# Constant products in TensorE's routing gap, and the second group's routing reordered, in a slot-attention and Switch-FFN kernel

## The chip, the cores and the metric

The kernel runs on one core of one Trainium2 chip. The metric is the device time in microseconds from launch to end, of which the median of several runs is taken. The core's engines run their own instruction streams side by side and wait for each other by semaphores: TensorE (PE, matrix products, which also does transposes), VectorE (DVE), ScalarE (ACT), GpSimd (POOL) and SyncE (SP, which issues most transfers). PE writes its results to eight banks of PSUM, from which ACT and DVE copy them.

## The reference

Four sequences of 512 tokens with 128 features pass two layers:

```python
x = x + slot_attention(layernorm(x), ctx, ...)     # 3 rounds of attention and a GRU cell
x = x + switch_ffn(layernorm(x), Wg, W1, W2)

def switch_ffn(t, Wg, W1, W2):                     # 8 experts, capacity 512/8 = 64 slots
    gates = softmax(t @ Wg)                        # logits and gates per token
    mask = one_hot(argmax(gates))                  # one expert per token
    gate = sum(gates * mask)
    pos = cumsum(mask, axis=tokens) * mask - mask  # place of a token in its expert's queue
    dispatch = mask * (pos < 64) * one_hot(pos, 64)
    expert_in = einsum("bnd,bnec->becd", t, dispatch)
    h = gelu(einsum("becd,edh->bech", expert_in, W1))      # 128 -> 512
    out = einsum("bech,ehd->becd", h, W2)                  # 512 -> 128
    return einsum("becd,bnec->bnd", out, dispatch * gate)
```

## The kernel before

The four sequences (batches 0 to 3) form two groups of two. The attention rounds of the two groups are interleaved, and the last half round is that of group 1, so the Switch layer of group 0 starts while group 1's GRU ends. The order of the work on each engine is written out by hand; a wait on a semaphore stands ahead of each step.

The Switch layer of a group goes through these steps on PE: `x2_back(b)` transposes the residual back to tokens; `logits(b)` makes the router's products; `positions(g)` counts the tokens ahead in an expert's queue by products with ones and a triangle; `dispatch(b)` gathers the tokens into expert slots by a product with a one-hot matrix, first with the high part of the normalized input (`x_hi`), then with the remainder (`x_lo`), 8 products of 512 columns per batch. Between these, DVE makes the statistics (`x2_stats`), the choice (`choose`), the slot of each token (`place`) and the one-hot matrix (`dispatch_hot`), and ACT the normalization (`x2_norm`), `x_high` and the copy of the dispatched tokens (`dispatched_out`).

The expert work comes in eight steps of two experts each, steps 0 to 3 for group 0 and 4 to 7 for group 1. `up(s)` makes 16 products with W1, `gelu(s)` on ACT the activation, `down(s)` 32 products with W2. For group 0, `y_out(s)` copies the result, SP stores it to a scratch table in DRAM, and after the fourth store GpSimd gathers each token's row (`fetch_rows`, eight indirect transfers; the row fetch below). For group 1 the result is split into high and low parts (`y_high` on ACT, `y_low` on DVE) and brought back to tokens on PE (`combine`), with one-hot matrices made from the slot numbers that `slot_rows(b)` spreads over partitions and `rows_out(b)` copies. `back(b)` transposes at the end, `gated_rows` and `gated_out` on DVE multiply by the gate and add the residual, and SP stores the output.

The second group's routing is woven between the first group's expert steps. `keep_clock(n)` issues n products of a matrix of ones with 512 columns, whose results nobody reads; it stands at the kernel's start.

Of the kernel before, what the change touches and what calls it, by code (L numbers as in the profile page):

```python
# [5 lines left out]
def slot_attention_and_switch_ffn(  # L6
# [25 lines left out]
    ACT = mybir.ActivationFunctionType  # L32
    AX = mybir.AxisListType.X

    P = 128
    B, N, D = x.shape
# [6 lines left out]
    BG = B // NG  # L43
# [19 lines left out]
    with ctx:  # L63
        def sb(name, shape, dt=f32):
            return ctx.enter_context(nc.sbuf_tensor(name, shape, dt))

        def sem(name):
            return ctx.enter_context(nc.semaphore(name))

        def sems(name, n):  # L70
# [33 lines left out]
        ones_b = sb("ones_b", [P, P], bf16)  # L104
# [70 lines left out]
        srow = q_b  # L175
# [8 lines left out]
        bank = [ps[:, i, :] for i in range(8)]  # L184
# [6 lines left out]
        acc_bank = [bank[4], bank[5]]  # L191
        back2_bank = [bank[4], bank[5], bank[0], bank[1]]
        choice_bank = [bank[6], bank[0]]
        row_bank = [bank[4], bank[5], bank[0], bank[1]]
        disp_bank = [bank[2], bank[3], bank[0], bank[1]]
        x_bank = [bank[6], bank[7], bank[2], bank[3]]
        late_x_bank = [bank[1], bank[0]]
# [27 lines left out]
        x2T, x2P, x2st, x2mv, x2rs, x2nm, x2ln, x2c, xhi, xlv = (  # L225
            sem(n) for n in ("x2T", "x2P", "x2st", "x2mv", "x2rs", "x2nm", "x2ln", "x2c", "xhi", "xlv"))
# [131 lines left out]
        def _(act):  # L358
# [82 lines left out]
            def x2_out(b):  # L441

                cs = slice(b * C, (b + 1) * C)
                act.wait_ge(x2P, b + 1)
                nc.scalar.activation(x2_tok[:, cs, :], back2_bank[b][:, :].rearrange("p (c d) -> p c d", d=D),
                                     ACT.Copy).then_inc(x2c, 1)
# [19 lines left out]
            def dispatched_out(b):  # L466

                act.wait_ge(xeP, b + 1)
                nc.scalar.activation(xe[:, :, b, :], disp_bank[b][:, :].rearrange("p (e c) -> p e c", c=CAP),  # L469
                                     ACT.Copy).then_inc(xeC, 1)  # L470

            def rows_out(b):

                act.wait_ge(srP, b - BG + 1)
                nc.scalar.activation(srow[:, b, :], row_bank[b][:, :], ACT.Copy).then_inc(srC, 1)

            def gelu_table():

# [54 lines left out]
            def gelu(s):  # L533
                if s == 1:
                    act.wait_ge(x2T, B)
                if s >= 2:
                    act.wait_ge(yP, s - 1)
                for e in range(2):
                    act.wait_ge(hidP, 2 * s + e + 1)
                    nc.scalar.activation(hid[s % 2][:, e, :, :],  # L540
                                         hid_bank[e][:, :].rearrange("p (j s) -> p j s", j=J),
                                         ACT.Gelu_apprx_tanh).then_inc(hidC, 1)

            def y_out(s):
                act.wait_ge(yP, s + 1)
                nc.scalar.activation(y_sb[:, s, :, :],
                                     y_bank[s % 2][:, 0:BG * D].rearrange("p (b d) -> p b d", d=D),
                                     ACT.Copy).then_inc(ysb, 1)
# [9 lines left out]
            def summed_out(b):  # L558
                act.wait_ge(accD, b - BG + 1)
                nc.scalar.activation(oT[:, b, :], acc_bank[b % BG][:, :], ACT.Copy).then_inc(oTs, 1)  # L560

            gelu(0)
            x2_out(2)
            x2_out(3)
            gelu(1)
            y_out(0)
# [4 lines left out]
            x_high(3)  # L571
            y_out(1)
            gelu(3)
            dispatched_out(2)
            y_out(2)
            dispatched_out(3)
            y_out(3)
            rows_out(2)
            rows_out(3)
            gelu(4)  # L580
# [9 lines left out]
            for c in range(C):  # L590
                n = (B - 1) * C + c
# [379 lines left out]
        def _(pe):  # L971
            mm = nc.tensor.matmul
            tr = nc.tensor.transpose

            def keep_clock(n):

                for _ in range(n):
                    mm(bank[2][:, 0:N], ones_b[:, :], ones_b[:, 0:1].broadcast_to([P, N]), start=True, stop=True)

            pe.wait_ge(dve_set, 2)  # L980
            keep_clock(7)
# [2 lines left out]
            def x_T(b):  # L984
                pe.wait_ge(x_in[b], 16)
                if b == 2:
                    pe.wait_ge(S[1]["n"], BG * ITERS)
                to = x_bank[b] if b < 2 else late_x_bank[b - 2]
                for c in range(C):
                    last = tr(to[:, c * P:(c + 1) * P], x_tok[:, b * C + c, :], ident[:, :])  # L990
                last.then_inc(xTp, 1)
# [161 lines left out]
            def x2_back(b):  # L1153

                if b < 2:
                    pe.wait_ge(S[1]["tz"], BG * ITERS)
                pe.wait_ge(x2T, b + 1)
                for c in range(C):
                    last = tr(back2_bank[b][:, c * P:(c + 1) * P], xT[:, b, c * P:(c + 1) * P], ident[:, :])
                last.then_inc(x2P, 1)  # L1160
# [13 lines left out]
            def positions(g):  # L1174

                pe.wait_ge(mk, g + 1)
                to = choice_bank[g][:, 0:CG * E].rearrange("p (b c) -> p b c", b=BG)
                of = mask[:, g * CG:(g + 1) * CG, :].rearrange("p (b c) e -> p b (c e)", b=BG)

                for k in range(1, C):  # L1180
                    mm(to[:, :, k * E:C * E], ones_b[:, :], of[:, :, 0:(C - k) * E], start=(k == 1),
                       stop=False, skip_group_check=True)
                mm(to, tri[:, :], of, start=False, stop=True, skip_group_check=True).then_inc(posP, 1)

            def slot_rows(b):

                g = b // BG
                pe.wait_ge(pl, 6 * g + 6)
                pe.wait_ge(xeC, B)
                for c in range(C):  # L1190
                    last = mm(row_bank[b][:, c * P:(c + 1) * P],
                              slot_r[:, b * C + c:b * C + c + 1].broadcast_to([P, P]),
                              ident_r[:, :], start=True, stop=True)
                last.then_inc(srP, 1)

            def dispatch(b):

                if b < BG:
                    pe.wait_ge(S[1]["n"], BG * ITERS)
                else:  # L1200
                    pe.wait_ge(x2c, B)
                for part in (x_hi, x_lo):
                    pe.wait_ge(xhi if part is x_hi else xlv, b + 1)
                    for c in range(C):
                        if part is x_hi:
                            pe.wait_ge(dsp, b * C + c + 1)
                        last = mm(disp_bank[b][:, :], part[:, b * C + c, :], disp[:, b % 2, c, :],  # L1207
                                  start=(c == 0 and part is x_hi), stop=(c == C - 1 and part is x_lo))
                last.then_inc(xeP, 1)
# [59 lines left out]
            logits(1)  # L1269
            x_T(2)  # L1270
            x_T(3)
            positions(0)
            dispatch(0)
            dispatch(1)

            def up(s):
                g, k = divmod(s, NP)
                for e in range(2):
                    ex_ = 2 * k + e
                    n = 2 * s + e  # L1280
                    if n >= 2:
                        pe.wait_ge(hidC, n - 1)
                    rhs = xe[:, ex_, BG * g:BG * (g + 1), :].rearrange("p b c -> p (b c)")
                    for j in range(J):
                        last = mm(hid_bank[e][:, j * BG * CAP:(j + 1) * BG * CAP],  # L1285
                                  W1_t[:, ex_, j * P:(j + 1) * P], rhs, start=True, stop=True)
                    last.then_inc(hidP, 1)

            def down(s):
                k = s % NP  # L1290
                pe.wait_ge(hidC, 2 * (s + 1))
                if s >= NP + 2:
                    pe.wait_ge(yl, s - NP - 1)
                elif s >= 2:
                    pe.wait_ge(ysb, s - 1)
                for i in range(BG):
                    for j in range(J):
                        for e in range(2):
                            last = mm(y_bank[s % 2][e * CAP:(e + 1) * CAP, i * D:(i + 1) * D],  # L1299
                                      hid[s % 2][:, e, j, i * CAP:(i + 1) * CAP], W2_t[:, 2 * k + e, j, :],  # L1300
                                      start=(j == 0), stop=(j == J - 1))
                last.then_inc(yP, 1)
# [24 lines left out]

            pe.wait_ge(w1_in, 16)
            pe.wait_ge(w2_in, 16)
            pe.wait_ge(xeC, BG)  # L1330
            up(0)
            x2_back(2)
            x2_back(3)
            up(1)
            logits(2)
            logits(3)
            down(0)
            up(2)
            positions(1)
            down(1)  # L1340
            up(3)
            dispatch(2)
            down(2)
            dispatch(3)
            down(3)
            slot_rows(2)
            slot_rows(3)
            up(4)
            up(5)
            down(4)  # L1350
# [35 lines left out]
```

## Time and profile before

| | |
|---|---|
| median of 3 runs | 149.27 us (149.03 to 149.75) |
| the profiled execution's own time | 149.79 us |
| its span, first to last instruction | 148.1 us |
| PE busy | 127.5 us, 86% |
| DVE busy | 95.1 us, 64% |
| ACT busy | 81.0 us, 55% |
| GpSimd busy | 33.7 us, 23% |
| mean granted TensorE clock | 0.951 |

All times in the rows below are microseconds from the start of that span, unless marked ns. A row of a timeline is a run of equal instructions: start, duration, engine, line, operation, result and operands, count, and in brackets the idle time ahead with what ended it. [...] The end of a product is modelled, and consecutive products overlap.

### The profile page before, as it was taken

What the parts mean: (1) busy time and instruction counts of PE and PEld (TensorE: products, weight loads), DVE (VectorE), ACT (ScalarE), POOL (GpSimd) and SP (SyncE); (2) the same over time, 40 slices, a digit from 0 to 9 for tenths busy, and PEclk for the clock granted to TensorE, in tenths of its full rate; (3) what the DMA queues carried; (4) which work ended last, traced back from release to release, by engine and by line L of the source; (5) the groups of instructions that cost most, each with busy time, mean ns of one, the idle gap of its engine ahead of it and who ended that gap; (6) DMA issues with size and microseconds to landing.
All of it is one profiled execution on the core that took longest, in us unless ns stands there. A gap on an engine that the chain in (4) does not pass through costs nothing.

```text
span 148.1 us, 2726 instructions
## 1 busy us (share of the span) xinstructions
PE 127.5 (86%) x1016; PEld 92.2 (62%) x1016; DVE 95.1 (64%) x305; ACT 81.0 (55%) x156; POOL 33.7 (23%) x54
## 2 busy tenths in 40 slices
PE   6759789899899899998978819799999999579960
PEld 2454366475475574754835717699988999469740
DVE  2893992399796996996998899744490040023751
ACT  1645672676747846866548679371972561313540
POOL 5670823100401304004000330015000047720000
PEclk9995999999999999999999965999999999959999
DMA  3989960000000000000000000000111011102024
GB/s 105 293 221 351 393 240 0 0 0 0 7 0 0 0 0 4 0 2 0 4 0 0 0 0 0 0 4 2 35 38 33 18 32 42 47 16 75 0 71 142
DMA packets 9197, 8.05 MB, mean 54 GB/s; under 512 B 601, under 2 KB 7028, under 8 KB 9184
## 3 DMA queue, kind: packets, MB, share of 16 engines
q1 hardware_dynamic: 8492, 7.28, 15.4%
q0 software_dynamic: 256, 0.40, 1.1%
q10 hardware_dynamic: 436, 0.20, 0.5%
q8 instruction: 8, 0.13, 0.4%
q14 instruction: 5, 0.04, 0.1%
HBM read 6.43 MB, written 1.57 MB: 54 GB/s over the span
## 4 chain that ended last, share of the span: by engine, by line
PE 69%; DVE 12%; ACT 9%; issue 4%; DMA 2%; POOL 2%; ACTq 0%; DVEq 0%
PE ps L1285 11%; PE ps L1299 11%; PE ps L1207 7%; PE ps L1106 7%; PE ps L1099 6%; PE ps L1133 6%; PE ps L1125 5%; ACT r_b L421 3%; PE ps L1311 3%; PE ps L1055 3%; DMA x_tok<-in_x_dram 2%; PE ps L1170 2%; DVE xn_tok L622 2%; PE ps L1065 2%; PE ps L1082 2%
## 5 line engine op out<-in xcount | busy, mean ns | idle before, releaser
L1285 PE MATMUL ps<-h,W_t 128*128 128x128 f32 x128 | 16.7, 287 | 0.8 <-ACT h L469 0.8
L1285 PEld LDWEIGHTS ps<-h,W_t 128*128 128x128 f32 x128 | 15.8, 200 | 1.9 <-issue 1.7
L1133 PE MATMUL ps<-attn,VW 32*128 32x256 f32 x144 | 12.9, 426 | 3.3 <-DVE ps L710 2.4
L428 ACT ACTIVATE ps<-ps,half_b 128x512 f32<-128x512 f32 x12 | 7.9, 662 | 13.6 <-PE ps L1106 13.6
L1125 PE MATMUL ps<-h,whhT 128*128 128x256 f32 x48 | 13.5, 403 | 0.0
L1106 PE MATMUL ps<-h,whhT 128*128 128x256 f32 x48 | 13.3, 398 | 0.0
L345 POOL DMA_INDIRECT y_tok<-y_rows,row_of x8 | 8.3, 1036 | 20.2 <-DMA y_rows<-y_sb 18.1
L710 DVE SCALAR_TENSOR_TENSOR ps<-r_b,ps 128x512 f32<-128x512 f32 x12 | 7.8, 693 | 7.7 <-ACT r_b L421 7.7
L1133 PEld LDWEIGHTS ps<-attn,VW 32*128 32x128 f32 x144 | 5.7, 182 | 10.2 <-DVE ps L710 4.8
L1099 PE MATMUL ps<-h,whhT 128*128 128x256 f32 x48 | 11.8, 384 | 0.0
L318 POOL TENSOR_SCALAR mse<-attn 128x8 f32<-128x8 f32 x6 | 1.2, 204 | 44.8 <-DVE attn L645 44.8
L910 DVE TENSOR_TENSOR y_lo<-ps,y_hi 128x256 fp32r<-128x256 f32 x4 | 1.7, 425 | 15.0 <-ACT y_hi L554 9.2
L1125 PEld LDWEIGHTS ps<-h,whhT 128*128 128x128 f32 x48 | 8.2, 189 | 4.3 <-ACT z_b L433 1.7
L421 ACT ACTIVATE r_b<-ps,half_b 128x512 f32<-128x512 f32 x12 | 7.6, 684 | 5.9 <-PE ps L1133 5.9
L1106 PEld LDWEIGHTS ps<-h,whhT 128*128 128x128 f32 x48 | 8.3, 190 | 2.8 <-issue 2.1
L321 POOL TENSOR_TENSOR rho<-mse,mhalf 128x8 f32<-128x8 f32 x6 | 9.8, 1639 | 0.5
L1099 PEld LDWEIGHTS ps<-h,whhT 128*128 128x128 f32 x48 | 8.5, 189 | 2.1 <-ACT n_b L439 0.8
L1299 PE MATMUL ps<-W_t,z_b 128*64 128x128 f32 x128 | 8.4, 276 | 1.4 <-issue 1.4
L433 ACT ACTIVATE z_b<-ps,half_b 128x512 f32<-128x512 f32 x12 | 7.6, 684 | 2.6 <-PE ps L1133 2.6
L717 DVE SCALAR_TENSOR_TENSOR d_b<-z_b,h 128x512 f32<-128x512 f32 x12 | 8.2, 692 | 0.9 <-ACT z_b L433 0.4
L1207 PE MATMUL ps<-disp,x_hi 128*128 128x512 f32 x16 | 6.0, 507 | 3.2 <-ACT x_hi L459 3.2
L1299 PEld LDWEIGHTS ps<-W_t,z_b 128*64 128x64 f32 x128 | 7.1, 136 | 2.6 <-issue 2.4
(168 smaller groups left out, 259.9 us busy)
## 6 DMA issues: line engine op xcount, KB each, us to landing
W_t<-in_L_ffn_W_dram SPq DMA_DIRECT2D x1, 2048.0 KB, 9.1
x_tok<-in_x_dram SPq DMA_DIRECT2D x4, 256.0 KB, 3.9
out_dram<-h SPq DMA_DIRECT2D x4, 256.0 KB, 2.3
y_rows<-y_sb SPq DMA_DIRECT2D x4, 128.0 KB, 1.8
n_b<-in_L_xattn_gru_whh_dram SPq DMA_DIRECT2D x1, 192.0 KB, 4.0
n_b<-in_L_xattn_gru_wih_dram SPq DMA_DIRECT2D x1, 192.0 KB, 3.5
y_tok<-y_rows,row_of POOLq DMA_INDIRECT x8
n_b<-in_ctx_dram ACTq DMA_DIRECT2D x1, 64.0 KB, 3.2
```

What stands on the lines that cost most here:

```text
L321: nc.gpsimd.tensor_tensor(rho[g][:, :], mse[g][:, :], mhalf[:, 0:NB], ALU.pow).then_inc(s["rho"], 1)
L345: nc.gpsimd.indirect_dma_start(out=y_tok[:, n, :], out_offset=None, in_=y_rows.ap(), in_offset=bass.IndirectOffsetOnAxis(ap=row_of[:, n:n ...
L421: nc.scalar.activation(halves(r_b[:, b, :]), RV[i], ACT.Tanh, bias=half_b[:, 0:1], scale=0.5).then_inc(s["tr"], 1)
L428: nc.scalar.activation(HV[i], HV[i], ACT.Identity, bias=half_b[:, 2:3]).then_inc(s["hb"], 1)
L717: v.scalar_tensor_tensor(out=d_b[:, b, :], in0=z_b[:, b, :], scalar=1.0, in1=h[:, b, :], op0=ALU.add, op1=ALU.mult).then_inc(s["zh"], 1)
L1099: mm(RV[i][:, hf, :], whhT[:, 0:P], h[:, b, hf * NH:(hf + 1) * NH], start=True, stop=False, skip_group_check=True)
L1106: last = mm(HV[i][:, hf, :], whhT[:, 2 * P:3 * P], h[:, b, hf * NH:(hf + 1) * NH], start=False, stop=False, skip_group_check=True)
L1125: mm(ZV[i][:, hf, :], whhT[:, P:2 * P], h[:, b, hf * NH:(hf + 1) * NH], start=True, stop=False, skip_group_check=True)
L1133: last = mm(to[:, hf, :], VW[b][p:p + M, gate * P:(gate + 1) * P], attn[g][p:p + M, :], start=False, stop=True, skip_group_check=True)
L1207: last = mm(disp_bank[b][:, :], part[:, b * C + c, :], disp[:, b % 2, c, :], start=(c == 0 and part is x_hi), stop=(c == C - 1 and part is ...
L1285: last = mm(hid_bank[e][:, j * BG * CAP:(j + 1) * BG * CAP], W1_t[:, ex_, j * P:(j + 1) * P], rhs, start=True, stop=True)
L1299: last = mm(y_bank[s % 2][e * CAP:(e + 1) * CAP, i * D:(i + 1) * D], hid[s % 2][:, e, j, i * CAP:(i + 1) * CAP], W2_t[:, 2 * k + e, j, :], ...
```

## The change

Three things change. `keep_clock` gets a bank to write to, and 14 of its products now stand on PE in the first group's routing, two ahead of `positions(0)` and twelve behind it, in bank 7. In the second group, `x2_back(2)` stands ahead of the first `up`, `positions(1)` one expert step earlier, and `down(2)`, `down(3)` ahead of the two dispatches, which form one block with the slot rows. The slot rows use two banks instead of four, and so wait for the copies of the first two residuals instead of the copies of the dispatched tokens; that wait now stands behind them. ACT's copies follow the same order.

```diff
-        row_bank = [bank[4], bank[5], bank[0], bank[1]]
+        row_bank = [bank[4], bank[5]]
...
-                nc.scalar.activation(srow[:, b, :], row_bank[b][:, :], ACT.Copy).then_inc(srC, 1)
+                nc.scalar.activation(srow[:, b, :], row_bank[b % BG][:, :], ACT.Copy).then_inc(srC, 1)
...
+            x2_out(2)
             gelu(0)
-            x2_out(2)
             x2_out(3)
...
             gelu(3)
+            y_out(2)
+            y_out(3)
             dispatched_out(2)
-            y_out(2)
             dispatched_out(3)
-            y_out(3)
             rows_out(2)
...
-            def keep_clock(n):
+            def keep_clock(n, to=2):
...
-                    mm(bank[2][:, 0:N], ones_b[:, :], ones_b[:, 0:1].broadcast_to([P, N]), start=True, stop=True)
+                    mm(bank[to][:, 0:N], ones_b[:, :], ones_b[:, 0:1].broadcast_to([P, N]), start=True, stop=True)
...
                 pe.wait_ge(pl, 6 * g + 6)
-                pe.wait_ge(xeC, B)
+                pe.wait_ge(x2c, BG)
                 for c in range(C):
-                    last = mm(row_bank[b][:, c * P:(c + 1) * P],
+                    last = mm(row_bank[b % BG][:, c * P:(c + 1) * P],
...
+            keep_clock(2, to=7)
             positions(0)
+            keep_clock(12, to=7)
             dispatch(0)
...
+            x2_back(2)
             pe.wait_ge(xeC, BG)
             up(0)
-            x2_back(2)
             x2_back(3)
             up(1)
             logits(2)
             logits(3)
             down(0)
+            positions(1)
             up(2)
-            positions(1)
             down(1)
             up(3)
+            down(2)
+            down(3)
             dispatch(2)
-            down(2)
             dispatch(3)
-            down(3)
             slot_rows(2)
             slot_rows(3)
+            pe.wait_ge(xeC, B)
             up(4)
```

On PE, from the transposes `x_T(2)` and `x_T(3)` (L990) over the positions (L1181, L1183) to batch 0's dispatch (L1207); the new rows are the constant products (L978):

```order
 L990 MATMUL ps<-ident,x_tok 128x128 x8
+L978 MATMUL ps<-ones_b 128x512 x2
 L1181 MATMUL ps<-mask,ones_b 128x2x24
 L1181 MATMUL ps<-mask,ones_b 128x2x16
 L1181 MATMUL ps<-mask,ones_b 128x2x8
 L1183 MATMUL ps<-mask,tri 128x64
+L978 MATMUL ps<-ones_b 128x512 x12
 L1207 MATMUL ps<-disp,x_hi 128x512 x4
```

The gap between the positions and the dispatch now holds twelve products, and two stand ahead of the positions. On PE again, the first expert steps behind the dispatches; L1285 (L1287 in the changed file) are the products of `up`, L1159 the transposes of `x2_back`, where each of `up`'s rows of 8 is one expert:

```order
-L1285 MATMUL ps<-h,W_t 128x128 x8
-L1159 MATMUL ps<-ident,xT 128x128 x8
-L1285 MATMUL ps<-h,W_t 128x128 x8
+L1159 MATMUL ps<-ident,xT 128x128 x4
+L1287 MATMUL ps<-h,W_t 128x128 x8
+L1159 MATMUL ps<-ident,xT 128x128 x4
+L1287 MATMUL ps<-h,W_t 128x128 x8
```

Batch 2's four transposes moved ahead of the first `up`; batch 3's stay between the first two. On PE at the end of group 0's expert steps, with L1299 (L1301) the products of `down`, L1207 the second group's dispatches and L1191 the slot rows:

```order
+L1301 MATMUL ps<-W_t,r_b 64x128 x16
+L1301 MATMUL ps<-W_t,z_b 64x128 x16
 L1207 MATMUL ps<-disp,x_hi 128x512 x4
 L1207 MATMUL ps<-disp,x_lo 128x512 x4
-L1299 MATMUL ps<-W_t,r_b 64x128 x16
 L1207 MATMUL ps<-disp,x_hi 128x512 x4
 L1207 MATMUL ps<-disp,x_lo 128x512 x4
-L1299 MATMUL ps<-W_t,z_b 64x128 x16
 L1191 MATMUL ps<-ident_r,slot_r 128x128 x8
```

`down(2)` and `down(3)` moved ahead of both dispatches, and the slot rows follow the dispatches directly. DVE's order is the same in both kernels.

## Rows read from the trace of the kernel before

**Rows 1.** The page's first section: busy time, share of the span, instructions.

```profile
PE 127.5 (86%) x1016; PEld 92.2 (62%) x1016; DVE 95.1 (64%) x305; ACT 81.0 (55%) x156; POOL 33.7 (23%) x54
```

**Rows 2.** The chain that ended last, from 90 us on: start, duration, what.

```profile
94.27 0.61 ACT h L469
...
95.01 2.02 PE ps L1285 x16
97.03 0.87 PE ps L1159 x8
...
112.99 2.04 PE ps L1207 x8
...
116.92 1.04 PE ps L1191 x8
...
121.70 1.90 PE ps L1299 x32
```

**Rows 3.** PE's timeline around the first group's positions and dispatch.

```profile
84.80 0.19 PE L1183 MATMUL ps<-mask,tri 128*128 128x64 bf16 x1
88.20 2.05 PE L1207 MATMUL ps<-disp,x_hi 128*128 128x512 f32 x4 [3.21 <-ACT x_hi L459]
```

**Rows 4.** Busy time by stretch: length, engines' busy time, granted clock, DMA share, GB/s.

```profile
82.50:85.90 3.40, 2.06 (x20) 1.71 (x19) 3.22 (x22) 1.35 (x4) 1.31 (x3) 1.00 0.00 0
86.00:92.70 6.70, 4.50 (x11) 3.56 (x12) 6.54 (x19) 6.19 (x14) 1.17 (x1) 0.50 0.00 0
92.80:95.00 2.20, 1.43 (x7) 0.84 (x6) 2.04 (x4) 0.89 (x2) 0.00 (x0) 1.00 0.00 0
```

**Rows 5.** PE's timeline at the kernel's start.

```profile
1.16 3.07 PE L978 MATMUL ps<-ones_b 128*128 128x512 bf16 x7 [1.16 <-DVE mhalf L602]
```

**Rows 6.** ACT's timeline in the first group's routing.

```profile
87.47 0.63 ACT L459 ACTIVATE x_hi<-x_tok 128x512 fp32r<-128x512 f32 x1
...
90.19 0.63 ACT L459 ACTIVATE x_hi<-x_tok 128x512 fp32r<-128x512 f32 x1
...
92.51 0.58 ACT L469 ACTIVATE h<-ps 128x512 f32<-128x512 f32 x1
```

**Rows 7.** DVE's timeline in the first group's routing.

```profile
85.68 0.22 DVE L799 TENSOR_TENSOR mpos<-ps,mask 128x64 f32<-128x64 f32 x1
...
88.39 0.69 DVE L770 TENSOR_TENSOR x_lo<-x_tok,x_hi 128x512 fp32r<-128x512 f32 x1
...
90.86 0.69 DVE L770 TENSOR_TENSOR x_lo<-x_tok,x_hi 128x512 fp32r<-128x512 f32 x1
...
92.86 0.69 DVE L740 SCALAR_TENSOR_TENSOR xT<-h,xT 128x512 f32<-128x512 f32 x1
```

**Rows 8.** ACT's timeline in the expert steps: copies of `y_out`, `y_high`, and GELUs (L540).

```profile
103.32 0.38 ACT L546 ACTIVATE y_sb<-ps 128x256 f32<-128x256 f32 x1 [3.00 <-PE ps L1299]
...
109.10 1.08 ACT L540 ACTIVATE z_b<-ps 128x512 f32<-128x512 f32 x2
...
116.97 0.38 ACT L546 ACTIVATE y_sb<-ps 128x256 f32<-128x256 f32 x1 [1.31 <-PE ps L1299]
...
121.74 0.60 ACT L540 ACTIVATE z_b<-ps 128x512 f32<-128x512 f32 x1 [0.24 <-PE ps L1285]
125.27 0.38 ACT L554 ACTIVATE y_hi<-ps 128x256 fp32r<-128x256 f32 x1 [2.94 <-remote]
```

**Rows 9.** GpSimd's timeline: first and last of the row fetch's eight transfers.

```profile
120.14 1.28 POOL L345 DMA_INDIRECT y_tok<-y_rows,row_of x1 [18.06 <-DMA y_rows<-y_sb]
...
129.56 1.00 POOL L345 DMA_INDIRECT y_tok<-y_rows,row_of x1 [0.30 <-issue]
```

**Rows 10.** Busy time by stretch beside and behind the row fetch, columns as in rows 4.

```profile
118.00:127.00 9.00, 9.00 (x103) 8.42 (x103) 2.19 (x5) 3.59 (x8) 5.34 (x6) 1.00 0.15 41
127.00:130.35 3.35, 0.96 (x10) 0.58 (x9) 0.00 (x0) 1.01 (x2) 2.74 (x3) 0.99 0.20 51
130.35:133.70 3.35, 3.35 (x12) 2.96 (x13) 1.27 (x4) 0.38 (x1) 0.21 (x1) 0.50 0.02 6
```

## The prediction

> **What bounds the kernel now.** I read four views in this order: the page's busy times, the chain of work that ended last, each engine's timeline around the edit, and the granted clock by stretch. On the page the tensor engine (PE) is the busiest engine [rows 1], but a share of the whole span says little, so the chain comes next. From 94 us on it runs almost without a break through PE, and its stage steps are the prices I use [rows 2]: an expert step's 16 up products 2.02 us, its 32 down products 1.90, the transposes of both batches 0.87, one batch's dispatch 2.04, the slot rows 1.04. Whatever makes the first `up` start earlier, or takes a PE piece out of this chain, should shorten the span until something else is late.
>
> PE's own timeline shows what comes before that [rows 3]. It ends the position products at about 84.99 and starts the first dispatch product at 88.20: 3.2 us with nothing. [...]
>
> **The change, part by part.**
>
> *Filler products in the gap.* Two stand ahead of the position products and 12 behind. [...] The two in front can push the positions by 0.1 us at most; VectorE reads them only at 85.68 [rows 7], 0.7 us after they were done.
>
> [...] Batch 0 starts at 88.2, and its low part finds `x_lo` at 88.39 + 0.69 = 89.08, so it ends at 90.25. Batch 1 cannot follow at once: its `x_hi` is ready at 90.19 + 0.63 = 90.82 [rows 6] and its `x_lo` at 91.55 [rows 7]. It runs 90.87 to 92.92. ScalarE is in the way once: the GELU table holds it until 92.51, then batch 0's copy of 0.58 ends at 93.09 [rows 6]. So batch 1's copy takes 93.09 to 93.70, and PE starts 0.13 behind a copy (94.88 to 95.01 [rows 2]): 93.83 instead of 95.01.
>
> *`x2_back(2)` ahead of the first `up`.* It needs the residual of batch 2, which VectorE ends at 92.86 + 0.69 = 93.55 [rows 7]. Four transposes cost half of 0.87, 0.44, so PE has them from 93.6 to 94.05. This holds up the first `up` by 0.22 (93.83 to 94.05) and takes 0.44 out of the chain behind it. Gain at the second `up` and later: 95.01 - 94.05 + 0.44 = 1.40 us. If the `x_T`, VectorE and ScalarE rows above stretch by 0.2, the gain shrinks by as much; I allow 1.0 to 1.6.
>
> *`positions(1)` one place earlier, `down(2)` and `down(3)` ahead of the dispatches.* No product is added or dropped, PE was already full here, so the order itself pays nothing. It costs nothing only while two covers hold. First, `down(3)` needs the second half of `gelu(3)`. On ScalarE that ends 6.86 us after `y_out(0)` starts (103.32 to 110.18 [rows 8]); `y_out(0)` now starts at 101.9, so the GELU is there at 108.8, or 109.3 with `x2_norm(2)` placed a little later. PE reaches `down(3)` at 109.5 (its end at 111.4, worked out in the next part, less 1.90). Cover 0.2 us at least; without it PE waits for the difference. Second, the new wait for both dispatched batches stands ahead of `up(4)`, with all of PE's later work queued behind. The slot rows (1.04) now lie between the last dispatch and that wait, and the copy takes 0.61 + 0.15. Cover 0.28. The slot rows themselves wait for copies that ended long before, and write banks that no dispatch uses.
>
> *The row fetch moves.* `y_out(3)` releases the last store of expert rows, and that the gather on GpSimd. Before: `y_out(3)` ended at 117.35 [rows 8], the fetch ran from 120.14 to 130.56 [rows 9], 2.79 behind it and 10.42 long. Now `down(3)` ends two dispatches and the slot rows ahead of `up(4)`: 116.56 - 1.04 - 4.08 = 111.44, so the fetch runs from about 114.6 to 125.1. Its readers on VectorE stand in the same order as before and come 7 us later, so an early fetch in itself gains nothing.
>
> It matters for another reason. From 127.00 to 130.35 PE was busy 0.96 us of 3.35 though no wait of its own is shown, and then ran at 0.50 until 133.7 [rows 10]. Together that is 2.39 + 3.35/2 = 4.07 us. All of it lies beside or just behind the fetch. Signals from PE came late too: `down(4)` ended at 123.60 [rows 2] and the copy that waits for it started at 125.27 [rows 8], whereas at 121.74 a GELU still followed its product at once. [...] The trace does not show a cause for PE's idle stretch, but it does show one beside a transfer. [...]
>
> I take the loss beside the fetch as the same 4.07 us, only earlier, since number, size and issuer of the transfers are unchanged. Its bounds are 0 (it was a coincidence of that stretch) and 4.07 + 2.1 (worked out under the second rival).
>
> *Sum.* The profiled execution took 149.79, which is 0.52 above the median of the runs shown, 149.27. 149.79 - 1.40 = 148.39 on that scale, and 147.87 on the median's. I predict 147.9, with 147.3 to 148.5 for this case alone.
>
> **Rivals.**
>
> *The clock falls in spite of the fillers.* For it: PE worked on logits, transposes and positions until 84.99 [rows 3], and the level fell only 1 us later [rows 4], so a short idle time was enough behind that work, and two fillers change little of it. Against: the other twelve start at once behind the positions, so there is next to no idle time. [...]
>
> *The fetch now hits `up(4)` and `up(5)`, and the kernel ends slower.* Signals became late between 1.6 us (121.74) and 3.5 us (123.60) after the fetch began. `up(4)` now ends at about 118.5, 3.9 us into the fetch, and `up(5)` needs `gelu(4)`, which needs that signal: where before both `up` steps were over. With the signal late by 125.27 - 123.60 = 1.67 and a GELU of 0.60, `up(5)`'s second half starts at 120.8 instead of 119.4: 1.4 us lost, and some 0.7 again at `up(6)`. If the old 4.07 us come on top, that is 147.87 + 2.1 = 150.0. It decides from a lateness of about 1.7 us on, where the whole gain is gone. Against it: while PE waits it sends nothing, which may be taken off the idle stretch.
>
> *The loss beside the fetch shrinks.* Earlier and mixed with waits, PE's idle time may not fall in one piece, and the clock may stay up: 147.87 - 1.68 = 146.2. Without any loss it would be 143.8. For it: nothing in the trace ties the 4 us to a particular piece of work. Against it: the same eight gathers run beside the same kind of products.
>
> **How the numbers follow.** Forecast 0.47; clock falls 0.12; fetch hits the `up` steps 0.18; loss shrinks to 146.2, 0.16; loss gone, 0.07. The range 145.9 to 149.9 leaves out the last and the upper half of the second rival, about 0.16. Half a per cent, about what a measurement of this kernel can tell, is 0.75 us: faster means below 148.5, slower above 150.0. Faster: 0.45 of the forecast, 0.23 of the shrunken loss, 0.04 of the first rival, 0.72. Same: 0.02, 0.08 and 0.06, 0.16. Slower: 0.10 of the second rival and 0.02 of the first, 0.12.
>
> **What the changed profile would show.** The granted clock stays at 1.00 from 84 to 94, the 16 dispatch products run in two pieces of about 2 us with a pause of 0.6 between, the four transposes start near 93.6 and the first `up` near 94.05. From there to `up(4)` at about 116.6 no wait stands on PE. The fetch starts near 114.6. Beside it PE's idle time and the low clock again sum to about 4 us, and the last products end near 140.1. I am wrong if the clock falls before 92, if `up(5)` waits for a GELU by more than a microsecond, if `down(3)` or `up(4)` waits, or if the loss beside the fetch is less than 2 or more than 5.

## The result, and the profile after

The changed kernel takes 145.01 us (median of 10, beside 149.45 for the kernel before). The ratio is 0.976, 95% interval 0.972 to 0.980. It is outside the predicted range of 145.9 to 149.9: faster, as forecast, but by 4.4 us in the medians where the sum gave 1.4. Runs of one kernel differ in where the granted clock, which the profile gives as a share of TensorE's full speed, falls: 11 of the 15 runs of the changed kernel taken with this result have a mean clock of 0.991 to 0.997, and 63 of 75 runs of the kernel before in the experiments below have 0.965 or less; a ratio is made from each kernel's runs near its fastest, so it need not be the ratio of the medians.

The first trace of the changed kernel has a span of 145.5 and an own time of 147.21, slower than most of its runs. The page's first rows:

```profile
span 145.5 us, 2754 instructions
...
PE 128.5 (88%) x1029; PEld 92.0 (63%) x1030; DVE 95.3 (66%) x305; ACT 80.7 (55%) x156; POOL 33.9 (23%) x54
```

PE's timeline through the first group's routing, which answers to [rows 3]:

```profile
84.03 0.38 PE L978 MATMUL ps<-ones_b 128*128 128x512 bf16 x1
84.41 0.23 PE L1181 MATMUL ps<-mask,ones_b 128*128 128x48 bf16 x3
84.49 0.19 PE L1183 MATMUL ps<-mask,tri 128*128 128x64 bf16 x1
84.52 2.77 PE L978 MATMUL ps<-ones_b 128*128 128x512 bf16 x12
87.90 1.17 PE L1207 MATMUL ps<-disp,x_hi 128*128 128x512 f32 x4 [0.61 <-ACT x_hi L459]
88.91 1.10 PE L1207 MATMUL ps<-disp,x_lo 128*128 128x512 f32 x4
90.62 1.17 PE L1207 MATMUL ps<-disp,x_hi 128*128 128x512 f32 x4 [0.62 <-issue]
91.63 1.08 PE L1207 MATMUL ps<-disp,x_lo 128*128 128x512 f32 x4
93.40 0.63 PE L1159 MATMUL ps<-ident,xT 128*128 128x128 f32 x4 [0.69 <-DVE xT L740]
93.86 1.95 PE L1287 MATMUL ps<-h,W_t 128*128 128x128 f32 x16
```

And the same stretches of busy time as in [rows 4], columns as there:

```profile
82.50:85.90 3.40, 3.35 (x25) 2.18 (x27) 3.15 (x23) 1.50 (x4) 1.52 (x4) 1.00 0.00 0
86.00:92.70 6.70, 5.47 (x22) 3.16 (x20) 6.47 (x19) 6.19 (x13) 0.95 (x1) 1.00 0.00 0
92.80:95.00 2.20, 1.60 (x15) 1.63 (x16) 2.06 (x7) 1.19 (x3) 0.00 (x0) 1.00 0.03 7
```

The clock is 1.00 throughout (it was 0.50 from 86.0 to 92.7), twelve fillers take 2.77 us and end 0.6 ahead of the dispatch, each batch's eight products take about 2.1, and the first `up` follows the four transposes. For the routing this is the prediction's picture nearly row by row.

Now PE beside the row fetch. GpSimd's first and last gather in this trace, against [rows 9]:

```profile
114.44 1.28 POOL L345 DMA_INDIRECT y_tok<-y_rows,row_of x1 [14.96 <-DMA y_rows<-y_sb]
...
124.05 1.00 POOL L345 DMA_INDIRECT y_tok<-y_rows,row_of x1 [0.30 <-issue]
```

PE from `up(4)` on, where L1287 is `up` and L1301 is `down`:

```profile
115.78 3.96 PE L1287 MATMUL ps<-h,W_t 128*128 128x128 f32 x32
119.67 1.97 PE L1301 MATMUL ps<-W_t,r_b 128*64 128x128 f32 x32
121.57 2.19 PE L1287 MATMUL ps<-h,W_t 128*128 128x128 f32 x16
123.68 0.43 PE L1301 MATMUL ps<-W_t,z_b 128*64 128x128 f32 x2
124.72 0.45 PE L1301 MATMUL ps<-W_t,z_b 128*64 128x128 f32 x4 [0.61 <-issue]
125.45 0.27 PE L1301 MATMUL ps<-W_t,z_b 128*64 128x128 f32 x1 [0.27 <-issue]
126.16 2.98 PE L1301 MATMUL ps<-W_t,z_b 128*64 128x128 f32 x25 [0.45 <-issue]
```

`up(4)` and `up(5)` go through without a wait. The idle time is still in `down(5)`, now 1.33 us in three pieces, and 25 of its products then take 2.98 us: the clock fell again at 126.2, and the row of busy time for these 2.98 us has it at 0.51.

A later trace of the same kernel (the third below) is one of the more usual runs, own time 144.88. PE at the same place:

```profile
122.97 0.32 PE L1301 MATMUL ps<-W_t,z_b 128*64 128x128 f32 x1
123.88 0.44 PE L1301 MATMUL ps<-W_t,z_b 128*64 128x128 f32 x4 [0.59 <-issue]
125.29 1.75 PE L1301 MATMUL ps<-W_t,z_b 128*64 128x128 f32 x27 [0.97 <-issue]
```

There PE is idle even longer (1.67 us), but the clock does not fall: the 27 products in 1.75 us ran at 1.00. The whole stretch from the first product of `up(4)` to the last transposes, as one row of busy time for each: the kernel before,

```profile
117.80:142.16 24.36, 21.75 (x211) 18.62 (x210) 7.77 (x23) 9.29 (x17) 8.29 (x8) 0.93 0.16 45
```

the changed kernel's first trace,

```profile
115.78:139.57 23.79, 22.24 (x210) 18.81 (x209) 7.88 (x23) 9.17 (x17) 7.19 (x7) 0.93 0.15 41
```

and its third:

```profile
114.93:137.25 22.32, 20.43 (x211) 17.47 (x210) 7.92 (x23) 9.17 (x17) 7.17 (x7) 1.00 0.16 43
```

The span can so be cut into six stages on PE, whose ends are single rows of each trace: (a) start to the transposes of the first residual, (b) to the first dispatch, (c) to the first `up` (in the changed kernel this holds the four transposes of `x2_back(2)`, which stood in (d) before), (d) to `up(4)`, (e) to the last transposes, (f) to the end. "Idle" is PE's idle time in (e) but for the 0.22 us in which every trace waits for a copy ahead of the last transposes; "clock" says whether it fell there.

| trace | a | b | c | d | e | f | idle, clock in e |
|---|---|---|---|---|---|---|---|
| before, first trace | 80.58 | 7.62 | 6.81 | 22.79 | 24.36 | 5.91 | 2.39, fell |
| before, again (e1) | 80.06 | 7.63 | 6.68 | 22.80 | 24.27 | 5.91 | 2.13, fell |
| changed, first trace | 80.28 | 7.62 | 5.96 | 21.92 | 23.79 | 5.91 | 1.33, fell |
| changed, second (e9) | 82.58 | 7.62 | 5.95 | 21.90 | 23.70 | 5.92 | 1.37, fell |
| changed, third (e13) | 79.45 | 7.62 | 5.96 | 21.90 | 22.32 | 5.92 | 1.67, kept |
| changed, fourth (e14) | 79.45 | 7.62 | 5.96 | 21.90 | 22.23 | 5.92 | 1.55, kept |

Nothing in (a) is edited. It differs by up to 3 us between runs, with a low clock of 6.83 us between 12.9 and 19.7 in the second trace and none in the third. From the first trace of before to the third of after: 1.13 in (a), 0.85 in (c), 0.89 in (d), 2.04 in (e), together 4.91, which is 149.79 less 144.88. Without (a) the change is worth 3.8 us where the clock is kept in (e) and 2.3 where it falls (0.85, 0.87, 0.57).

### The profile page after: what moved, and what is told of

Same layout as the page of the kernel before. It is cut to its first block, busy times and chain, and to the rows that moved or that the text cites. A ratio compares the mean times of both kernels' runs of the same rounds, so it can differ in the third digit from the quotient of the medians.

```text
span 145.5 us, 2754 instructions
## 1 busy us (share of the span) xinstructions
PE 128.5 (88%) x1029; PEld 92.0 (63%) x1030; DVE 95.3 (66%) x305; ACT 80.7 (55%) x156; POOL 33.9 (23%) x54
## 4 chain that ended last, share of the span: by engine, by line
PE 67%; DVE 16%; ACT 10%; issue 3%; POOL 1%; ACTq 0%; DVEq 0%
PE ps L1301 12%; PE ps L1287 10%; PE ps L1106 7%; PE ps L1099 6%; PE ps L1133 6%; PE ps L1125 5%; ACT r_b L421 4%; PE ps L1313 3%; PE ps L1207 3%; PE ps L978 2%; PE ps L1170 2%; DVE xn_tok L622 2%; PE ps L1055 2%; PE ps L1082 2%; DVE ps L710 2%
## 5 line engine op out<-in xcount | busy, mean ns | idle before, releaser
L1287 PE MATMUL ps<-h,W_t 128*128 128x128 f32 x128 | 16.1, 279 | 0.0
L1133 PE MATMUL ps<-attn,VW 32*128 32x256 f32 x144 | 12.9, 426 | 3.3 <-DVE ps L710 2.4
L1287 PEld LDWEIGHTS ps<-h,W_t 128*128 128x128 f32 x128 | 15.1, 192 | 0.5 <-issue 0.3
L1301 PE MATMUL ps<-W_t,z_b 128*64 128x128 f32 x128 | 10.0, 303 | 1.3 <-issue 1.3
L1301 PEld LDWEIGHTS ps<-W_t,z_b 128*64 128x64 f32 x128 | 8.4, 152 | 2.5 <-issue 2.1
L903 DVE TENSOR_SCALAR comb<-q_b,pair_iota 128x512 fp32r<-128x512 f32 x8 | 3.6, 486 | 8.9 <-ACT q_b L475 8.1
```

Source lines behind the costliest of these rows:

```text
L1133: last = mm(to[:, hf, :], VW[b][p:p + M, gate * P:(gate + 1) * P], attn[g][p:p + M, :], start=False, stop=True, skip_group_check=True)
L1287: last = mm(hid_bank[e][:, j * BG * CAP:(j + 1) * BG * CAP], W1_t[:, ex_, j * P:(j + 1) * P], rhs, start=True, stop=True)
```

## The experiments

The theory formed from this: the extra gain lies in (e), beside the gathers, where PE loses less in the new order and the clock falls in fewer runs. The rival: it lies in the routing gap, which costs other runs of the kernel before more than the first trace shows.

**e1, the kernel before once more.** No edit.

> The kernel before, unchanged, for a second trace and the granted clock of each run. Theory one (the extra gain lies beside the row fetch): its runs show a mean clock near 0.95, one low-clock stretch in the routing gap and one behind the row fetch in most runs, time ratio 1.00. Theory two (the routing gap costs more in other runs than in the first trace): the low-clock stretch at the routing gap is longer than 6.8 us or begins earlier in this trace, ratio 1.00. Time 149.5 by both.

149.41 (ratio 1.000, 0.992 to 1.007). The low clock in the routing gap is again 6.83 us long, and it falls again behind the gathers, for 3.41. The rival's longer gap does not show.

**e2, the fillers alone.**

```diff
...
+            keep_clock(2, to=7)
             positions(0)
+            keep_clock(12, to=7)
```

> Only the 14 constant products. The prediction's sum: dispatch ends 1.2 us earlier and that stays to the end, about 148.2. Theory one: no more than that, 148.2. Theory two: most of the 4.4 us, 145.5 to 146.5.

148.21 (ratio 0.983, 0.975 to 0.990). Stage (c) is 5.59 instead of 6.68 to 6.81, so 1.1 to 1.2 us, and (d) is unchanged at 22.80. This is the forecast's price, and not the rival's. Stage (e) in this trace has the old order and a kept clock, and is still 1.2 us longer than the 22.32 of the changed kernel's third trace, with 2.67 us of idle time:

```profile
115.91:139.46 23.55, 20.66 (x210) 17.16 (x210) 7.75 (x23) 9.29 (x17) 8.28 (x8) 1.00 0.17 47
```

**e3, all but the fillers.**

```diff
-            keep_clock(2, to=7)
             positions(0)
-            keep_clock(12, to=7)
```

> The changed order without the 14 constant products: the routing gap runs at the low clock as before. The prediction's sum: 0.4 us of transposes at most, about 149.0. Theory one (the earlier row fetch costs less): about 3.4 us off, 146. Theory two: 149.0.

147.47 (0.982, 0.976 to 0.989). The routing gap runs at 0.50 and (c) is 7.33 with the transposes in it, but (d) is 22.02 and (e) 23.76. The order alone brings 2.35 us in the medians, more than the sum gave it, and less than theory one wanted. Its trace, in which the clock fell in (e), shows 0.85 us of that: (c) to (e) take 53.11 there, and 53.96 in the first trace of before.

**e4, the fillers and the transposes, with the old order of the second group.**

```diff
...
+            keep_clock(2, to=7)
             positions(0)
+            keep_clock(12, to=7)
...
+            x2_back(2)
             pe.wait_ge(xeC, BG)
             up(0)
-            x2_back(2)
```

> The constant products and the transposes of batch 2 ahead of the first up, with the old order of positions, dispatches, down steps and slot rows. The prediction's sum: 1.4 us off, 148.0. Theory one: 148.0, since the fetch stays where it was beside down(4) to down(5). Theory two: 145.0 to 146.0, the same as the whole change.

148.84 (1.001, 0.996 to 1.006). (c) and (d) together are 28.24 against 29.60 in the first trace of before, which is the predicted 1.4 within 0.1. But (e) is 24.91 with 2.11 idle and the clock fallen; the median is 1.0 us below the 149.82 of before in this series. Between this kernel and the changed one stands only the order of positions, dispatches, `down` steps and slot rows, with the copies and banks that go with it, and 3.8 us in the medians. Part of that is the clock. One fall of 3.41 us takes the mean clock to 0.988 (1 - 3.41/2/147; this trace has one such fall and a mean of 0.988), and all 12 runs of this kernel have 0.988 or less, while 18 of the 25 listed runs of the changed kernel have 0.991 or more, so the clock did not fall for that long anywhere in them.

**e15, only that order**, with the positions, the slot rows' banks and ScalarE's copies as in the change, but neither the fillers nor the transposes.

```diff
...
+            positions(1)
             up(2)
-            positions(1)
             down(1)
             up(3)
+            down(2)
+            down(3)
             dispatch(2)
-            down(2)
             dispatch(3)
-            down(3)
             slot_rows(2)
             slot_rows(3)
+            pe.wait_ge(xeC, B)
             up(4)
```

> The kernel before with only the second group's block: positions one step earlier, down(2) and down(3) ahead of the dispatches and slot rows. If the block alone moves the gathers to where they cost less: idle 1.3 us instead of 2.1 to 2.7, up(4) to the last transposes 23.7 or less, up(0) to up(4) 22.4 instead of 22.8, median 147.5 to 148.0. If it needs the constant products for that: 149.0.

147.06 (0.988, 0.982 to 0.994). (d) is 22.43, 0.36 less than before, and (e) 22.22 with 1.32 idle and the clock kept:

```profile
119.54:141.76 22.22, 20.68 (x211) 17.44 (x210) 7.87 (x23) 9.17 (x17) 7.18 (x7) 1.00 0.16 44
```

So the block does this by itself, without the constant products.

**e5 and e6, no gathers, in the changed kernel and in the one before.** `y_tok` keeps the zeros it is set to.

```diff
-            fetch_rows(0)
-            fetch_rows(1)
...
-                dve.wait_ge(y_got[b], 16 * C)
+                dve.wait_ge(y_zero, 1)
```

> The changed kernel without the eight gathers; the rows of batches 0 and 1 are read as zeros, so their expert part is left out. Theory one (the gathers themselves cost PE its idle time and the late signals): from the first product of up(4) to the last transposes 19.5 us instead of 23.8, no idle time, no low clock there, about 142.3. Rival (PE loses the time at this place of its program whatever GpSimd does): 145.0 and the same idle time.

> The kernel before without the eight gathers, same part left out. Theory one: 4 us off, about 145.5, with the routing gap's low clock as before. Rival: 149.5. If the two kernels without gathers differ by 2.0 or less, the rest of the 4.4 us of the whole change lies beside the gathers.

145.73 and 145.31, ratios 0.968 (0.952 to 0.983) and 0.980 (0.970 to 0.990). The first median is far above the expected 142.3, since four of six runs have a mean clock of 0.971 to 0.973, like the traced one, in which the clock is low for 6.83 us in (a); the stage shows what was asked. The stretch (e) of the changed kernel without gathers:

```profile
117.88:137.82 19.94, 19.72 (x211) 17.13 (x210) 7.85 (x23) 9.38 (x17) 0.00 (x0) 1.00 0.10 28
```

In the kernel before it is 19.89:

```profile
116.55:136.44 19.89, 19.68 (x210) 17.08 (x209) 7.83 (x23) 9.29 (x17) 0.00 (x0) 1.00 0.12 35
```

In both PE is idle only for the 0.22 us ahead of the last transposes and the clock stays at 1.00. The gathers therefore cost 24.36 - 19.89 = 4.5 us before (3.7 in e2, which kept the clock), and 2.4 (clock kept) or 3.9 (fallen) after. (d) is 22.79 and 21.90, as with the gathers; (c) is 6.12 and 5.96, since the clock came back after 3.41 us in the routing gap of e6.

**e8, plain loads in place of the gathers.** SyncE issues eight loads of 128 rows each, as many rows of the same table; they are not the rows that the routing chose.

```diff
-            fetch_rows(0)
-            fetch_rows(1)
...
+            sp.wait_ge(y_zero, 1)
+            sp.wait_ge(y_put, 16 * NP)
+            for n in range(CG):
+                sp.dma_start(y_tok[:, n, :], y_rows.ap()[n * P:(n + 1) * P, :]).then_inc(y_got[n // C], 16)
```

> The changed kernel, the eight gathers replaced by eight plain loads of as many rows from the same table, issued by SyncE; the rows are not the chosen ones. If the bytes written cost PE the time: 145.0 and PE idle for 1.3 us. If the gathers' issue on GpSimd does: about 142.3, as without them.

144.28 (0.971, 0.960 to 0.982), and for (e):

```profile
116.73:136.64 19.91, 19.68 (x211) 17.12 (x210) 7.85 (x23) 9.38 (x17) 0.00 (x0) 1.00 0.16 45
```

As without any fetch. It is not the amount of data, but the gathers as GpSimd issues them. The run does not separate the issuer from the indirect form or the pace: SyncE issued its eight loads in 3.66 us, where the eight gathers took 10.6.

**e7, the gathers held back in the changed kernel.**

```diff
             pool.wait_ge(y_put, 16 * NP)
+            pool.wait_ge(hidC, 2 * NP + 2)
             fetch_rows(0)
```

> The changed kernel, its gathers held back until the first GELU of step 4 and its pair are done, which is about where they began in the kernel before against PE's work (up(4) plus 2.5 us). Theory one (what counts is which PE work lies beside the gathers): idle time back to 2.1 to 2.7 us and the low clock behind it in most runs, 147 to 148. Rival (the order of PE's blocks alone made the loss smaller): 145.0.

146.53 (0.991, 0.981 to 1.001). They begin 3.66 us behind `up(4)`; in the kernel before it was 2.34 behind, in the changed one 1.34 ahead. PE is idle for 1.64, now in `up(7)` and `down(6)`, (e) is 22.55 and the clock is kept:

```profile
117.58:140.13 22.55, 20.68 (x210) 17.43 (x209) 7.58 (x23) 9.17 (x17) 8.27 (x8) 1.00 0.15 43
```

The time is 0.6 to 1.5 us above the changed kernel's medians, and the traced run (147.79) has 6.83 us of low clock in (a). Idle time and clock in (e) did not return to the old values: the theory's expectation missed, and (e) is within 0.3 us of the changed kernel's 22.32, as the rival wanted. So lateness alone does not bring the old loss back, and that the place of the gathers makes the difference is not shown.

**e10, the gathers in two halves.**

```diff
             fetch_rows(0)
+            pool.wait_ge(hidC, 2 * NP + 6)
             fetch_rows(1)
```

> The changed kernel, batch 1's four gathers held back until the GELU of step 6 is done. In every trace so far PE's idle time began 7 to 10 us after the first gather. If something fills up while eight gathers follow each other, four at a time leave PE no idle time: up(4) to the last transposes 20 to 20.5 us, median 143.3. If each gather costs by itself, wherever it lies: 21.5 to 22.3 us and 145.0 as before the split.

143.43 (0.974, 0.968 to 0.981). GpSimd's timeline, the last gather of the first half and the first of the second:

```profile
119.80 1.00 POOL L345 DMA_INDIRECT y_tok<-y_rows,row_of x1 [0.30 <-issue]
125.98 1.00 POOL L345 DMA_INDIRECT y_tok<-y_rows,row_of x1 [5.18 <-ACT r_b L541]
```

and the stretch (e):

```profile
116.75:136.65 19.90, 19.68 (x210) 17.11 (x209) 7.79 (x23) 9.38 (x17) 7.25 (x7) 1.00 0.18 49
```

Eight gathers are made, and PE loses nothing. The second four run from 9.2 to 14.2 us behind the start of `up(4)`, where in e7 gathers also ran and PE lost 1.64. So it is not each gather that costs, nor this place by itself, but many of them without a pause; of smaller numbers in a row, only four were tried.

**e12, the same pause in the kernel before.** The diff is that of e10.

> The kernel before with batch 1's four gathers held back in the same way. If eight gathers in a row are the cause of the loss: up(4) to the last transposes 20 to 21 us instead of 23.6 to 24.4, median about 146.5. If each costs by itself: 149.5.

145.43 (0.988, 0.979 to 0.998). Here the pause is 2.61 us. (e) is 20.60, against 24.3 to 24.4, with the clock kept:

```profile
117.11:137.71 20.60, 19.82 (x211) 17.08 (x210) 7.71 (x23) 9.07 (x17) 8.46 (x8) 1.00 0.19 52
```

The only idle time but for the usual 0.22 us is 0.56, and that is a wait for `y_low`. The pause alone brings the old order to the level of the changed kernel (145.96 in the same series).

**e11, the pause and fillers early on.** Ten more constant products in PE's idle stretches between 9 and 19 us.

```diff
+            keep_clock(4)
             norm_T(1)
...
             wih_T()
+            keep_clock(3, to=7)
             v_wih(0)
...
             v_wih(2)
+            keep_clock(3, to=7)
```

> As the split fetch, with ten more constant products in PE's three idle stretches between 9 and 19 us. The low clock there of 3.4 to 6.8 us, which some runs of all kernels have, should be rarer: median 143.3 or 0.2 less, and the runs near 149 gone. If the products come too late or at the low clock, they delay the first round by up to 1 us: 144.3.

142.95 (0.973, 0.969 to 0.976), the fastest version here. Its trace keeps the clock all through; between 8 and 20 us its row is

```profile
8.00:20.00 12.00, 10.41 (x68) 5.72 (x70) 9.69 (x44) 6.86 (x17) 6.44 (x12) 1.00 0.93 320
```

against the changed kernel's second trace, in which (a) is 82.58 instead of 79.80:

```profile
8.00:20.00 12.00, 9.53 (x47) 5.50 (x47) 8.96 (x40) 4.92 (x12) 6.90 (x12) 0.72 0.92 332
```

One of its six runs is still at 145.63, with a mean clock of 0.997, so that run is not longer by the clock. The early fillers are not shown to remove the longer runs, and 0.5 us between e10 and e11 is within what their intervals leave open.

**e9, e13, e14, the changed kernel again.** No edit.

> The changed kernel once more, for a second trace. Theory one (beside the gathers PE loses less in the new place, and in most runs the clock does not fall behind it): median 145.0, no low clock between 90 us and the end, from the first product of up(4) to the last transposes 21.5 to 22.3 us, against 23.6 to 24.4 of the old order. Rival (the gain lies in the routing gap and in the blocks, the loss beside the gathers is unchanged): that stretch is 23.5 or more in this trace too.

> The changed kernel, one more trace. Both traces of it so far show the clock fallen beside the gathers, and most of its runs are faster than these. If those runs differ by the clock alone: no low clock from 90 us to the end, PE idle for 1.3 us as before, up(4) to the last transposes 22.1 us (23.8 less half of 3.41), own time 145.0 to 145.5. If they lose less idle time as well: idle under 1 us.

> The same, in case the trace before it falls on a run with the low clock again.

e9: 145.96 (0.990, 0.978 to 1.001; the kernel before had two runs at 147 in that series). Its trace shows the clock fallen in (e) at 23.70, as the rival wanted, and (a) at 82.58. e13 and e14: 144.88 and 144.84, clock kept, (e) 22.32 and 22.23 with idle times of 1.67 and 1.55. The faster runs of the changed kernel are faster by the clock, not by less idle time: 22.3 + 3.41/2 = 24.0, and 23.7 to 23.8 was measured where it falls.

## Why the prediction was wrong

**The step that failed** is "I take the loss beside the fetch as the same 4.07 us, only earlier". With the same number, size and issuer, the loss in the prediction's own terms (idle time and half of the low clock) became 1.67 and 1.55 us in the traces of the changed kernel that keep the clock, below the 2 that it named as a sign of being wrong, and 3.04 and 3.08 where it falls. Against the kernels without gathers it became 2.4 us (22.3 - 19.9) where the clock is kept and 3.9 where it falls, from 4.5. Two things make that up. PE's idle time went from 2.1 to 2.7 us in the four traces of the old order (before, e1, e2, e4) to 1.3 to 1.7 in the six of the new one (e3, e15 and four of the changed kernel). And the clock fell beside the gathers in three of those four old traces and in three of the six new ones; by the mean clocks it fell for 3.41 us in at most 7 of the 25 listed runs of the changed kernel. The rival "the loss beside the fetch shrinks", with a chance of 0.16, had half of this: its 146.2 lets the clock stay up and keeps the 2.39 us of idle time, which shrank as well. I had no row for the claim that a moved fetch costs the same.

In sum, the forecast had 1.40 us in (c) and (d) and nothing in (e). Measured were 1.74 and, where the clock is kept, 2.04, together 3.78. From the median of 149.45 that gives 145.67; the other 0.66 us down to 145.01 lie in no edited stage, and (a), which no edit touches, differs by more than that between runs.

**The fillers** did what they were for, in about the size put down for them: 5.59 against 6.68 to 6.81 in (c), where the sum had 1.2. They came 0.22 us apart (2.77 less the 0.38 of one, over eleven), at a granted clock of 1.00. The seven of [rows 5] came 0.42 us apart (they start from 1.16 to 3.69), nearly twice that, and the profile gives a granted clock of 1.00 for them too (1.16 to 4.23), so the granted clock does not account for that spacing. The sum put a batch's dispatch at the 2.04 us of [rows 2], though this gap ran at 0.50 before [rows 4]; at 1.00 it took 2.11 (87.90 to 90.01) and 2.09 (90.62 to 92.71). The clock did not fall behind the fillers, against the first rival: in each of the eleven traces with them (e2, e4, e5, e7 to e11, e13, e14 and the first of the changed kernel) it is 1.00 through the routing gap, and in each of the six without them (before, e1, e3, e6, e12, e15) it fell there, for 3.41 us in e6 and 6.83 in the others. What the kernel would take if it fell in spite of them, no run shows, and how they hold it, no trace shows.

**The transposes** brought 0.14 net where the sum had 0.22: (c) 5.59 to 5.96, (d) 22.80 to 22.28 (e2 to e4).

**"The order itself pays nothing"** was mis-sized: 0.36 to 0.38 in (d), by e15 and by 22.28 to 21.90 from e4 to the changed kernel. The same pieces take less in the new order. In the chain of after, two `down` steps in a row take 3.65 and the slot rows 0.84, against 2 x 1.90 and 1.04 in [rows 2]:

```profile
107.58 3.65 PE ps L1301 x64
111.22 3.87 PE ps L1207 x16
115.09 0.84 PE ps L1191 x8
```

**The covers held**, the second barely. `gelu(3)` ended at 108.51 and `down(3)` began at 109.30. The last copy of dispatched tokens ended at 115.73 and the first product of `up(4)` started at 115.78, in the third trace at 114.88 and 114.93, so the cover of 0.28 was all but used up. PE shows no wait there, and the chain goes from the slot rows to `up(4)` without a pause. The fetch began at 114.44, predicted 114.6.

**The rival on `up(4)` and `up(5)`** did not come about, though signals were late. In the third trace `down(4)` ended at 120.78 and its copy came 4.6 us later; nothing on PE needed it by then:

```profile
119.49 0.60 ACT L540 ACTIVATE z_b<-ps 128x512 f32<-128x512 f32 x1 [0.80 <-PE ps L1287]
125.39 0.38 ACT L554 ACTIVATE y_hi<-ps 128x256 fp32r<-128x256 f32 x1 [5.30 <-remote]
```

**What stays open:** what in a row of gathers holds PE and its signals up, and why the loss is smaller in the new order. Idle time and late signals end together: that copy starts 0.10 us after PE resumes at 125.29; in the first trace PE resumes at 126.16 and the copy starts at 126.24, in e7 at 132.90 and 132.98. One hold-up behind both is likely, but not shown. No loading of instructions falls into these pieces either: the last transfers ahead of them on the DMA queues that the profile names "instruction" lie between 117 and 120 us in the first trace, whose idle time starts at 124.1, and between 123 and 124 in the kernel before, whose idle time starts at 127.0. The two traces of the changed kernel that keep the clock have more idle time (1.67 and 1.55) than the two that lose it (1.33 and 1.37), so what decides the fall in a given run is open too.

## What to carry to other kernels

Where a profile shows an engine idle without a wait beside transfers that another engine issues, take those transfers out once before pricing a change that moves them; here that alone named 4.5 us. Eight gathers on GpSimd that follow each other without a pause cost TensorE 2.3 to 5.0 us here, and a wait between two groups of four cost nothing in the changed kernel, as their reader comes late (in e10 the last gather ended at 130.96, and the rows of its batch are read from 133.58). Constant products in a routing gap paid 1.1 to 1.2 us, since the engine behind the gap is on the chain and the copies it waits for could follow.

## What the runs showed of the hardware that I had not expected

Eight gathers of 128 rows of 512 B, issued by GpSimd back to back in 10.4 to 10.6 us, left PE idle for 1.3 to 2.7 us, with no wait of its own, 7 to 10 us after the first; copies that wait for PE's signals came 1.7 us late in the kernel before and 4.6 in the changed one. Beside eight plain loads of as many rows there was no such idle time. Four gathers, a pause of 5 us, and four more: none in the changed kernel. The stretch (e) took 19.91 us beside the plain loads and 19.94 with no fetch, and 22.2 to 24.9 beside eight gathers in a row, so here the loads cost PE nothing and the gathers did. Where PE was held, no run shows.
